# First expert weights: from a load per block to a copy per block on VectorE

## The diff under test

All eight W1 are loaded once (2 MB, ahead of W2) and stay on chip. For each block VectorE reads the expert's number into a register and copies that expert's 128x512 f32 into a ring of two; TensorE waits for the copy. The copy of block i + 1 stands at the head of VectorE's tick i, ahead of its gate multiply, and may start when the first product of block i - 1 is done; the copy of block 0 stands in tick 0, which on VectorE comes behind the normalization of half 1 and half 0's "origin" step (lines 1041 to 1050). SyncE's queue has only the two fetches and the two settlings left. Each engine now has a list of its own (`word@tick` stands before that tick). In the four layers each engine's order is what it was. Among the blocks, half 1's rank stands before tick 2 instead of behind it, its place before tick 5 instead of behind tick 6, its sends before GpSimd's tick 3 (behind the answers of blocks 0 and 1) instead of behind tick 6, and its origin before tick 20 instead of behind it.

```diff
-WAYS, ANSWERS = 6, 12
+WAYS, ANSWERS = 2, 12
...
-    last_steps = [
-        ("logits", last, E, 0, 0), ("rank", last, E, 0, 0), ("head", last, T, 1, 0), ("place", last, E, 0, 0),
-        ("mix", last, T, 1, 0),
-    ]
-    last_steps += [("send", last, E, 0, c) for c in range(HC)]
-    last_steps += [
-        ("divide", last, T, 1, 0), ("divide", last, T, 1, 1), ("out", last, T, 1, 0),
-        ("stats", last, F, 1, 0), ("final", last, F, 1, 0), ("stats", last, E, 1, 0), ("normal", last, E, 1, 0),
-        ("origin", last, E, 0, 0),
-    ]
-    amid = {
-        1: [("turn", last, E, 1, 0), ("logits", last, E, 1, 0)], 2: [("rank", last, E, 1, 0)],
-        6: [("place", last, E, 1, 0)], BLOCKS - 3: [("origin", last, E, 1, 0)], BLOCKS + 8: [("merge", last, E, 0, 0)],
-    }
-    amid[6] += [("send", last, E, 1, c) for c in range(HC)]
-    for i in range(TICKS):
-        last_steps.append(("tick", last, E, 0, i))
-        last_steps += amid.get(i, [])
-    last_steps.append(("merge", last, E, 1, 0))
...
+TAIL = {
+    "PE": """
+        logits.e00@0 head.t10@0 place.e00@0 mix.t10@0 out.t10@0 turn.e10@2 logits.e10@2 place.e10@5
+    """,
+    "DVE": """
+        rank.e00@0 place.e00@0 divide.t10@0 divide.t11@0 out.t10@0 stats.f10@0 final.f10@0 stats.e10@0 normal.e10@0
+        origin.e00@0 rank.e10@2 place.e10@5 origin.e10@20 merge.e00@32 merge.e10@47
+    """,
+    "ACT": """
+        rank.e00@0 head.t10@0 mix.t10@0 out.t10@0 turn.e10@2 rank.e10@2
+    """,
+    "POOL": """
+        send.e00@0 stats.f10@0 stats.e10@0 send.e10@3
+    """,
+}
...
+def tail_steps(engine):
+
     last = DEPTH - 1
+    placed = {i: [] for i in range(TICKS + 1)}
+    for entry in TAIL[engine].split():
+        word, tick = entry.split("@")
+        key = key_of(word, last)
+        placed[int(tick)] += [key[:4] + (c,) for c in range(HC)] if key[0] == "send" else [key]
+    return [key for i in range(TICKS + 1) for key in placed[i] + [("tick", last, E, 0, i)][:TICKS - i]]
...
+        w1_now = at("w1_now", [P, WAYS, FF], 40832)
...
-        w1_now = sb("w1_now", [P, WAYS, FF])
+        w1_all = sb("w1_all", [P, EXPERTS, FF])
...
+                    sp.dma_start(w1_all[:, :, :], w1.rearrange("e d f -> d e f")).then_inc(w_loaded, 16)
...
-            for i in range(NBLK):
-                h, b = i // BLOCKS, i % BLOCKS
-                if i == 0:
-                    sp.wait_ge(experts_known, 1)
-                if i == BLOCKS - 5:
-                    fetch(1)
-                if b == 0 and h:
-                    sp.wait_ge(experts_known, h + 1)
-                if i >= WAYS:
-
-                    sp.wait_ge(h_full, i - WAYS + 1)
-                e = sp.value_load(expert_of[0:1, h, b:b + 1], min_val=0, max_val=EXPERTS - 1)
-                sp.dma_start(w1_now[:, i % WAYS, :], w1[bass.ds(e, 1), :, :].rearrange("o d f -> d (o f)")).then_inc(w1_in[i % WAYS], 16)
-                if i == WAYS - 1:
-                    fetch(0)
-                if i == BLOCKS + 12:
-                    settle(0)
+            fetch(0)
+            fetch(1)
+            settle(0)
...
-                        pe.wait_ge(w1_in[i % WAYS], 16 * (i // WAYS + 1))
+                        pe.wait_ge(w1_ready, i + 1)
...
+            def copy_first(i):
+
+                h, b = i // BLOCKS, i % BLOCKS
+                if i >= WAYS:
+
+                    dve.wait_ge(h_full, i - WAYS + 1)
+                if b == 0:
+                    dve.wait_ge(experts_known, h + 1)
+                e = dve.value_load(expert_of[0:1, h, b:b + 1], min_val=0, max_val=EXPERTS - 1)
+                nc.vector.tensor_copy(w1_now[:, i % WAYS, :],
+                                      w1_all[:, bass.ds(e, 1), :].rearrange("p o n -> p (o n)")).then_inc(w1_ready, 1)
...
+                    if i == 0:
+                        dve.wait_ge(w_loaded, 16 * 2)
+                        copy_first(0)
+                    if i + 1 < NBLK:
+                        copy_first(i + 1)
```

More of the change, by code:

```diff
@@ L125, in all_steps @@
-def all_steps():
-    last = DEPTH - 1
+TAKES = {
+    "PE": ("turn", "values", "project", "score", "head", "mix", "out", "logits", "place", "tick"),
+    "DVE": ("stats", "normal", "final", "project", "soft", "rest", "divide", "out", "rank", "place", "origin", "tick", "merge"),
+    "ACT": ("turn", "values", "part", "soft", "rest", "head", "mix", "out", "rank", "tick"),
+    "POOL": ("stats", "project", "bias", "send", "tick"),
+}
+ORDERS = {
+    "PE": """
+        head.t10- score.s00 mix.t10- out.t10- head.s00 score.s01 mix.s00 head.s01 mix.s01 out.s00 turn.s10
+        project.s10 turn.t00 project.t00 values.s10 values.t00 score.s10 head.s10 score.s11 mix.s10 head.s11
+        score.t00 mix.s11 out.s10 head.t00 mix.t00 turn.t10 project.t10 out.t00 values.t10 score.t10 turn.e00
+        turn.s00+ project.s00+ values.s00+
+    """,
+    "DVE": """
+        soft.s00 rest.s00 divide.t10- divide.t11- out.t10- stats.f10- soft.s01 rest.s01 divide.s00 final.f10-
+        stats.s10 divide.s01 normal.s10 out.s00 stats.t00 normal.t00 project.s10 project.t00 soft.s10 rest.s10
+        soft.s11 rest.s11 divide.s10 soft.t00 rest.t00 divide.s11 out.s10 stats.t10 normal.t10 divide.t00
+        divide.t01 project.t10 out.t00 stats.f00 final.f00 stats.e00 stats.s00+ soft.t10 normal.e00
+        normal.s00+ rest.t10 project.s00+
+    """,
+    "ACT": """
+        head.t10- mix.t10- soft.s00 rest.s00 out.t10- head.s00 soft.s01 mix.s00 rest.s01 head.s01 mix.s01
+        out.s00 turn.s10 turn.t00 part.s10 values.s10 values.t00 soft.s10 rest.s10 head.s10 part.t00 soft.s11
+        mix.s10 rest.s11 head.s11 mix.s11 soft.t00 rest.t00 out.s10 head.t00 mix.t00 turn.t10 out.t00 part.t10
+        values.t10 soft.t10 turn.e00 turn.s00+ rest.t10 part.s00+ values.s00+
+    """,
+    "POOL": """
+        bias.s00 stats.f10- stats.s10 bias.s10 stats.t00 project.s10 project.t00 stats.t10 bias.f00 bias.f10
+        project.t10 stats.f00 stats.e00 stats.s00+ project.s00+
+    """,
+}
@@ new lines, in key_of, with layer_steps @@
+def key_of(word, n):
+    step, what = word.rstrip("+-").split(".")
+    return step, n + word.count("+") - word.count("-"), what[0], int(what[1]), int(what[2])
+def layer_steps(n, engine):
+    keys = [key_of(word, n) for word in ORDERS[engine].split()]
+    return [key for key in keys if 0 <= key[1] < DEPTH and (key[2] != E or key[1] == DEPTH - 1)]
+def tail_steps(engine):
+    last = DEPTH - 1
+    placed = {i: [] for i in range(TICKS + 1)}
[4 more added lines that the diff above has]
+    return [key for i in range(TICKS + 1) for key in placed[i] + [("tick", last, E, 0, i)][:TICKS - i]]
@@ L127, in all_steps @@
+def all_steps(engine):
     first_steps = [
@@ L131, in all_steps @@
     ]
-    last_steps = [
-        ("logits", last, E, 0, 0), ("rank", last, E, 0, 0), ("head", last, T, 1, 0), ("place", last, E, 0, 0),
-        ("mix", last, T, 1, 0),
-    ]
-    last_steps += [("send", last, E, 0, c) for c in range(HC)]
-    last_steps += [
-        ("divide", last, T, 1, 0), ("divide", last, T, 1, 1), ("out", last, T, 1, 0),
-        ("stats", last, F, 1, 0), ("final", last, F, 1, 0), ("stats", last, E, 1, 0), ("normal", last, E, 1, 0),
-        ("origin", last, E, 0, 0),
-    ]
-    amid = {
-        1: [("turn", last, E, 1, 0), ("logits", last, E, 1, 0)], 2: [("rank", last, E, 1, 0)],
-        6: [("place", last, E, 1, 0)], BLOCKS - 3: [("origin", last, E, 1, 0)], BLOCKS + 8: [("merge", last, E, 0, 0)],
-    }
-    amid[6] += [("send", last, E, 1, c) for c in range(HC)]
-    for i in range(TICKS):
-        last_steps.append(("tick", last, E, 0, i))
-        last_steps += amid.get(i, [])
-    last_steps.append(("merge", last, E, 1, 0))
-    return first_steps + [step for n in range(DEPTH) for step in layer_steps(n)] + last_steps
+    return [key for key in first_steps if key[0] in TAKES[engine]] + [
+        key for n in range(DEPTH) for key in layer_steps(n, engine)] + tail_steps(engine)
 USES = {"project": (4, 0, 0, 0), "values": (0, 0, 0, 2), "score": (0, 1, 0, 0), "turn": (0, 0, 2, 0),
@@ L176, in numbered, with plan @@
 def numbered():
[L177 to L185, removed]
+    out = {}
+    for engine in ("PE", "DVE", "ACT", "POOL"):
+        used, seen = [0, 0, 0, 0], {}
+        for key in all_steps(engine):
+            step, kind = key[0], key[2]
+            if key in out:
+                continue
+            out[key] = Step(key, seen.get(step, 0), used)
+            seen[step] = seen.get(step, 0) + 1
+            takes = (0, 0, 2, 2 if kind == S else 4) if step == "mix" else USES.get(step, (0, 0, 0, 0))
+            if step == "tick":
+                takes = (0, 0, int(group_of(key[4]) is not None), int(key[4] > 0))
+            used = [a + b for a, b in zip(used, takes)]
     return out
 STEPS = numbered()
-PLAN = list(STEPS.values())
+def plan(engine):
+    return [STEPS[key] for key in all_steps(engine)]
 BRANCH = {S: SPATIAL, T: TEMPORAL}
@@ L328, in metaformer @@
```

(26 more changed lines are left out.)

## The program it belongs to

```python
t = _to_tokens(x)
xf = _ln_t(t)                                # 2048 tokens, 128 features
probs = softmax(xf @ Wr)                     # 8 experts
w, idx = top_k(probs, 2)
for each expert e:
    h = gelu(xf @ W1[e])                     # 128 -> 512
    acc += gates[:, e] * (h @ W2[e])         # 512 -> 128
x = t + acc
```

## The kernel as it stood

| What | Value |
|---|---|
| time, median of 3 runs (lowest to highest) | 761.39 us (761.25 to 763.01) |
| the profiled execution's own time, and its span | 761.09 us, 759.1 us |
| TensorE / VectorE / ScalarE / GpSimd busy | 67% / 69% / 38% / 33% |
| mean granted TensorE clock | 0.806 of full |
| W1 loads (`w_now<-in_w`) | 46 of 256 KB, 3.0 us to landing each |
| W2 load (`w_all<-in_w`), all experts, once | 2,048 KB, 17.7 us |
| VectorE's gate multiply, L1060, 128x128 f32, mean | 350 ns |
| VectorE's multiply of 128x512 f32, L914, one in the chain | 0.73 us |
| VectorE's add of 128x1024 f32, L829 | 1.22 us |
| VectorE's add of 128x256 f32, L1068 and L1070, mean | 423 and 424 ns |

### Profiler output for the unedited kernel

How to read it: one execution, slowest core, us unless ns; L and a number is a source line. 1 busy time by engine, 2 the same in 40 slices (tenths; PEclk the granted TensorE clock), 3 DMA queues, 4 the chain that set the end, 5 groups by cost and what they waited for, 6 DMA issues and landing times.

```text
span 759.1 us, 20584 instructions
## 1 busy us (share of the span) xinstructions
PE 509.2 (67%) x8574; PEld 411.2 (54%) x8574; DVE 521.1 (69%) x1438; ACT 285.5 (38%) x436; POOL 250.1 (33%) x197
## 2 busy tenths in 40 slices
PE   0587786566877755666694765676856545967993
PEld 0373674445646643554474545635734435957992
DVE  6779757976996678779957785998579744511312
ACT  0444731443355324432552434327414212422430
POOL 5424103340250231403503322233033072576452
PEclk9989577778887776889868868897788566997997
DMA  3000017000000100000000000000000044537653
GB/s 112 1 2 1 2 42 263 3 2 16 1 2 3 30 1 3 2 16 1 2 3 29 2 2 2 16 0 3 3 1 3 2 133 121 148 115 238 203 185 104
DMA packets 22718, 34.49 MB, mean 45 GB/s; under 512 B 3266, under 2 KB 12612, under 8 KB 22564
## 3 DMA queue, kind: packets, MB, share of 16 engines
q1 hardware_dynamic: 20132, 28.00, 12.3%
q0 software_dynamic: 2496, 5.18, 1.9%
HBM read 26.95 MB, written 9.33 MB: 48 GB/s over the span
## 4 chain that ended last, share of the span: by engine, by line
issue 33%; DVE 31%; PE 17%; POOL 11%; ACT 4%; DMA 4%; SPq 1%; POOLq 0%; DVEq 0%; ACTq 0%
DVE rope L914 5%; DVE x_nrm L868 5%; DVE rope L904 5%; PE score L786 4%; PE small L798 4%; POOL dispatched L467 4%; POOL rstd L428 4%; DVE stats L820 3%; PE score L641 3%; PE turn L590 3%; PE small L696 2%; DVE rope L915 2%; POOL x_bias L458 2%; DVE mv L839 1%; DVE x_res L885 1%
## 5 line engine op out<-in xcount | busy, mean ns | idle before, releaser
L428 POOL TENSOR_TENSOR rstd<-veps,mhalf 128x8 f32<-128x8 f32 x28 | 46.4, 1657 | 291.4 <-DVE veps L843 291.4
L540 ACT ACTIVATE probT<-turn 128x512 f32<-128x512 f32 x96 | 54.2, 595 | 94.7 <-PE turn L590 94.2
L590 PE MATMUL turn<-ident,prob 128*128 128x128 f32 x384 | 71.8, 348 | 17.7 <-ACT prob L534 17.7
L439 POOL TENSOR_TENSOR kR<-rope,rope 128x512 f32<-128x512 f32 x32 | 43.8, 1368 | 118.1 <-DVE rope L904 118.1
L933 DVE TENSOR_REDUCE top<-score 128x16 f32<-128x1024 f32 (+1 forms) x48 | 58.4, 1218 | 32.2 <-PE score L666 32.1
L666 PE MATMUL score<-kE,qT 32*32 32x64 f32 (+1 forms) x3072 | 62.7, 276 | 20.9 <-issue 9.5
L534 ACT ACTIVATE prob<-prob 128x1024 f32<-128x1024 f32 x48 | 49.7, 1053 | 68.0 <-DVE prob L935 68.0
L666 PEld LDWEIGHTS score<-kE,qT 32*32 32x32 f32 (+1 forms) x3072 | 53.4, 132 | 32.7 <-issue 23.4
L590 PEld LDWEIGHTS turn<-ident,prob 128*128 128x128 f32 x384 | 58.0, 181 | 21.8 <-ACT prob L534 19.1
L1060 DVE TENSOR_SCALAR y_sb<-small,gate 128x128 f32<-128x128 f32 x46 | 15.8, 350 | 77.2 <-PE small L798 77.2
L527 ACT ACTIVATE kE<-kR,hmask 128x512 f32<-128x512 f32 x64 | 42.2, 716 | 65.2 <-POOL kR L439 65.2
(11 more groups left out here) (113 smaller groups left out, 1019.8 us busy)
## 6 DMA issues: line engine op xcount, KB each, us to landing
w_now<-in_w SPq DMA_DIRECT2D x46, 256.0 KB, 3.0
dispatched<-in_slots_init SPq DMA_DIRECT2D x2, 1518.0 KB, 10.1
slots<-dispatched SPq DMA_DIRECT2D x6, 396.0 KB, 4.4
w_all<-in_w SPq DMA_DIRECT2D x1, 2048.0 KB, 17.7
pairs<-answers SPq DMA_DIRECT2D x8, 256.0 KB, 4.0
ws<-in_w_s SPq DMA_DIRECT2D x4, 257.0 KB, 2.7
wt<-in_w_t SPq DMA_DIRECT2D x4, 257.0 KB, 2.7
x_in<-in_x SPq DMA_DIRECT2D x2, 512.0 KB, 4.2
```

The source lines that it names most:

```text
L428: nc.gpsimd.tensor_tensor(rstd[:, q.nth % 4, :], veps[:, q.nth % 4, :], mhalf[:, :], ALU.pow).then_inc(rstd_ready, 1)
L439: nc.gpsimd.tensor_tensor(kR[:, tile % 2, :], rope1[:, (2 * tile) % 4, :], rope2[:, (2 * tile) % 4, :], ALU.add).then_inc(rope_sum, 1)
L540: nc.scalar.activation(probT[:, q.nth % 2, 2 * k:2 * k + 2, 2 * h:2 * h + 2, :].rearrange("p k g n -> p k (g n)"), turn[:, u % 2, :].rearr ...
L590: last = nc.tensor.transpose(turn[:, u % 2, j * P:(j + 1) * P], src, ident[:, :])
```

## A guess before measuring

Late sends and the full answer ring hold block 17 to about 687.5 us; 28 blocks at 1.87 us, 3.4 us merge and some 2 us clock and origin put block 45 near 745 us against 743.07 us. Forecast 763 us, range 755 to 773.

## On the chip

New time over old: 1.0102, so slower.

| | before | after |
|---|---|---|
| time, median (lowest to highest) | 761.41 us (757.97 to 763.08, 10 runs) | 769.04 us (767.22 to 771.01, 10 runs) |
| ratio, 95% interval | | 1.0102 (1.0085 to 1.0119) |
| profiled execution and its span | 761.09 us, 759.1 us | 762.84 us, 760.9 us |
| wait of TensorE's first products for W1, blocks only | 13.1 us, for loads | 18.3 us, for copies |
| mean granted TensorE clock, 632 to 660 us | 0.88 | 0.74 |

The changed kernel is 1.0% slower. Its profiled execution was shorter than all its timed ones, and the blocks began early in it: the first turn of half 0's slots, TensorE's first work on them, starts at 629.92 us, against 632.45 us before. So the two traces are compared from that turn on. From there to the end of the span it is 126.65 us before and 130.98 us after. A second profiled execution of the changed kernel (766.03 us) has 131.25 us.

What follows compares the result with a forecast made beforehand.

Steps and rivals of the forecast that it cites:

- the late start: Block 0 waits for VectorE's origin step: about 641.4 us instead of 634.45 us, and rank starts about 4.5 us later.
- The prediction's other way: Half 1's sends come no later than before, block 17 starts near 682 us, time about 757 us; faster had chance 0.30.
- the long wait before block 18: TensorE's 11.78 us wait for a W1 load goes, but block 17 starts at about 687.5 us, a block behind before.
- the ring of 12 answers: Block 2's answer stands behind the sends, so the ring stops VectorE and its copies at block 14 until about 686 us.
- The hold of rank and place: On VectorE rank and place hold up copies; half 1's slots known at about 662.5 us instead of 657.01 us.
- low clock and the origin step: Between block 17 and block 45, some 2 us of low clock and origin step are added.
- The earlier places of half 1's routing: Among the blocks, half 1's earlier places give back little, since rank and place now hold up copies too.
- The pace: From block 17 on, 28 blocks at 1.87 us each; a tick leaves about 1.2 us for a copy, so it just holds.
- the copy's own term: One VectorE copy with its register read takes 1.1 us: 0.7 us for the copy, 0.4 us for the read.
- The merge: In the blocks after block 17, half 0's merge on VectorE holds up copies for 3.4 us.

## Afterwards

### Why the prediction was right, and where its sum was short

**Main cause.** The change made the kernel slower, 769.0 us against 761.4 us, because the copy of block 0 stands on VectorE behind half 1's last normalization and half 0's origin step, so the blocks start 7.4 us later, counted from the first turn of half 0's slots (TensorE's first work on them, from which all places in this section count). A late first block delays half 1's turn, rank, place and sends on their way through the same engines, and the answers of block 2 and on stand behind those sends. Two runs show it from both sides. With nothing changed but a wait of TensorE for the origin step ahead of block 0, the old kernel took 769.1 us (7.8 us more). With only the copies of blocks 0 and 1 moved ahead of that normalization, the changed kernel took 761.6 us (7.4 us less; 3.7 us less in the traces, from the first turn of slots to the end).

**The direction, and the late start (right).** The prediction said slower, since block 0 would wait for the origin step and rank would start some 4.5 us later. Rank starts at 17.6 us against 13.2 us before, 4.4 us later. The prediction's other way, half 1's sends no later than before and some 757 us, didn't come: the last send starts at 51.6 us against 44.4 us.

**That the long wait before block 18 would be paid back elsewhere (right).** TensorE had stood 11.78 us there for a W1 load queued behind the fetch of half 1. That wait went, and yet block 18 came 5.1 us later, at 60.2 us against 55.1 us. As predicted, the ring of 12 answers stopped VectorE at block 14, and with it the copies; block 17 came at 56.7 us for the predicted 55.1 us (687.5 us, less 632.45 us for the first turn before). The wait for loads didn't hide the late start either: with the late start alone in the old kernel it was still there, 11.88 us, and everything behind it had moved. No run takes this wait alone out of the old kernel, so what it cost there by itself is not shown.

**The hold of rank and place (right in kind, too small).** The prediction let rank and place hold up copies, and put half 1's slots 5.5 us later and block 45 2 us later. They came 6.8 us and 4.4 us later, so this term was short by 1.3 us at the slots, and the sum by 2.4 us at block 45, of which 1.6 us were there at block 17. With one copy ahead, TensorE waited 3.42 us before block 3 (behind rank) and 2.44 us before block 6 (behind place), and the first product after each wait took 2.08 us where 1.06 us is usual. The granted clock was 0.50 (1.2 GHz) for 3 to 4 us behind each of these two waits, where it had been full (2.4 GHz) before the change. The lower mean from 632 to 660 us, 0.74 of full against 0.88, holds the late start as well: the clock first rose to full some 13 us after the first turn of slots, against some 6.5 us before. From block 17 to the end of the blocks it was full, where the prediction had put some 2 us for low clock and the origin step. That this hold is the second cost was shown by a ring of four with copies three blocks ahead: with the copies early in both, it took 752.0 us where the ring of two took 761.6 us, and no product waited for a copy.

**The earlier places of half 1's routing (right).** The prediction gave them little because rank and place would now hold up copies. Under the copies with a ring of two they gain nothing that can be told: 768.5 us with the old places, 769.0 us with the new. Alone, with the loads from HBM kept, they make the kernel faster, 756.2 us. So the change held a gain of some 5 us that its own held-up copies took away (761.6 us with the new places, the ring of two and the first two copies early), and the first copy's place cost the rest. The copies themselves are no loss: with the first ones early and the ring of four, the kernel took 752.0 us, less than the new places with loads.

**The pace (right; the copy's own term was too large).** A copy with its register read was put at 1.1 us of the 1.2 us that a tick leaves. Most copies took 0.43 us, and 0.39 us lay between the gate multiply and the copy, 0.82 us in all, and in steady stretches the blocks came every 1.79 us as before. The 0.7 us had been taken from line 914, which is a shuffle out of PSUM and not a multiply; the table of the kernel before calls it one by mistake. A multiply of a 128x512 f32 tile by a table within SBUF took 0.68 us in the median on line 904, a copy 0.43 us. The two lines in the trace of the kernel before (shortest, median and longest ns):

```profile
L904 DVE TENSOR_TENSOR rope<-rope,cs_s x32: 672/681/772, 24.6 to 511.1; 128x512 f32<-128x512 f32 x32
...
L914 DVE STREAM_SHUFFLE rope<-score x64: 714/731/752, 23.4 to 575.0; 128x512 f32<-128x512 f32 x64
```

The Trainium skill, on its page "VectorE: DVE Perf Modes", section "The perf-mode tier table (the rule you actually need)", gives an f32 copy within SBUF twice the rate of a two-input operation; the trace agrees in direction, with a ratio of 0.68 to 0.43 at this size.

**The merge (right in kind, too large).** Half 0's merge was given 3.4 us of held-up copies; TensorE waited 2.21 us before block 33.

**Open.** The mechanism and the direction were right, the size too small: the predicted rise was some 2 us, the medians differ by 7.6 us, and the traces by 4.3 to 4.6 us from the first turn of slots to the end. In the two profiled executions of the changed kernel that turn came at 629.9 and 632.9 us, and in those of the six other kernels at 632 to 638 us. The predicted 763 us took the way to the blocks as unchanged. Whether the other 3 us lie in that way, or in blocks that took longer in the executions without a trace, these runs don't show. Nor do the traces show that the one load of all W1 lengthens that way: the turn came at 632.5 to 634.2 us in the three kernels with a load per block and at 629.9 to 638.3 us in the five executions with copies.

### What to carry to other kernels

When a load moves from a queue onto a busy engine, look for what stands ahead of its first use and of every use behind a long step on that engine. A ring of two, one block ahead, was emptied here by rank, place and merge, each longer than the 1.8 us of a block, and the stall goes to whatever the waiting engine owes to others, here the routing of the next half. Issue the first copies as soon as their data are known, and let the ring reach as far ahead as the longest step (here rank, 4.7 us). A long wait in a profile is not yet a gain: here 11.78 us of it went, and the kernel became slower. Undo it alone, or add its rival alone, before you count it.

### What the runs showed of the hardware

The gap ahead of a copy, which holds the register read, is nearly as long as the copy: in steady ticks some 0.39 us pass between the gate multiply and the copy, against the copy's 0.43 us. The prediction had put 0.4 us for the read. The trace lists 57 ns for the register operation itself, and no run separates the rest of the gap. The lines are the copies of the changed kernel, half 1's sends before and after, and one of the sends after (in a group the mean ns of one stands after the busy time):

```profile
L857 DVE COPY w_now<-w_all 128x512 f32 x46 | 20.8, 453 | 20.8 <-issue 17.2 <-PE score L811 2.6 <-DVE code_of L1076 0.8
```

```profile
L467 POOL DMA_INDIRECT dispatched<-routed,slot_idx x16 | 15.3, 957 | 6.0 <-issue 4.0 <-DVE slot_idx L1030 1.5 <-DVE y_sb L1060 0.6
...
L488 POOL DMA_INDIRECT dispatched<-routed,slot_idx x16 | 15.7, 984 | 11.6 <-DVE slot_idx L1067 7.0 <-issue 4.3 <-DVE y_sb L1102 0.3
```

```profile
663.46 1.19 POOL L488 DMA_INDIRECT dispatched<-routed,slot_idx  x1 [0.30 <-issue]
```

Copies on VectorE and indirect transfers issued by GpSimd can hold each other up where they overlap: half 1's 16 sends took 984 ns each in the mean, against 957 ns before, and single ones 1.19 us, as the one at 663.46 us beside the copies at 663.31 and 664.10 us; single copies took up to 0.67 us. In all five traces with copies the mean lies at 977 to 1,012 ns, in the three with loads at 957 to 958 ns. The Trainium skill, on its page "SBUF — State Buffer", section "SBUF: two separate sides", says that an f32 copy on VectorE locks GpSimd out of writing descriptors while it runs. The trace agrees in direction; for copies of 0.43 us it cost the 16 sends together 0.4 us (16 x 27 ns), which decides nothing here.
